# A two-layer transformer on one core: finer first pieces in the first attention, and a second expert layer that adds into the rows of the output

### Which function is being tuned?

```python
x = x + _L0_xattn_ref(_layernorm(x), ctx_1024, ctx_1024, fside, fside, mask_BxS2, fside_SxS2, ...)
x = x + _L0_ffn_ref(_layernorm(x), ...)      # 14 experts, 512 wide, top 2 of each token
x = x + _L1_xattn_ref(_layernorm(x), ctx_1024, ctx_1024, mask_SxS2, ...)
x = x + _L1_ffn_ref(_layernorm(x), ...)      # one shared expert and 8 experts, 1024 wide, top 2 of each token
```

```python
shared = new_gelu(xf @ Wfc_s + bfc_s) @ Wproj_s + bproj_s
for e in range(N_EXPERTS):
    h = new_gelu(xf @ Wfc[e] + bfc[e]) @ Wproj[e] + bproj[e]
    routed = routed + h * gate[:, e:e + 1]
```

### Which lines change?

Two independent parts.

**First attention.** On SP, `load_x(1)` moves ahead of `padu`, `amh` and the first half of `fside`, and `load_w(3)` behind the first four halves of `fside`. On DVE, `ln_scales(1)` moves to the front, and the mask of tiles 1 to 15 is made in four pieces, one for each later group: tiles 1 to 3 after tile 0's minima, and the others in the iterations b = 1, 5 and 9. On POOL, `root(1)` and `normed(1)` move ahead of tile 0's two `bias`.

**Second expert layer.** The shared expert runs on all 16 tiles in its own phase, and SP stores each finished tile of X to the output there. The routing also makes `share`, the weight of each place of each slot; a second instruction per chunk marks it, beside the one for the rows, and `dst` becomes the token's own row of the output (padding places point past its end and are left out by a bound on the index). In `experts`, for each slot, POOL gathers the present rows of the output for the slot's tokens (`get_sums`, after the scatter of the slot before has landed), DVE makes `yb` = (products + bias) * share + rows, and POOL scatters `yb` to the same rows. The shared tiles at the end, the loads, the weighted adds and the stores there are gone. In both expert layers DVE reads the expert's number before it waits for the products.

```diff
-SHARED_FIRST = 14
-ON_DVE = 10
-LOAD_ORDER = (0, 10, 1, 2, 11, 3, 4, 12, 5, 6, 13, 7, 14, 8, 9, 15)
-STORE_ORDER = (0, 1, 10, 2, 11, 3, 4, 12, 5, 13, 6, 7, 14, 8, 9, 15)
...
             load_ctx(0)
+            load_x(1)
             pad = a["mask_BxS2_bf0"].rearrange("b s -> (b s)").rearrange("(o n) -> o n", o=1)
...
             load_fs(0, 0)
             load_w(2)
-            load_x(1)
             load_fs(0, 1)
-            load_w(3)
             load_ctx(1)
             load_fs(1, 0)
             load_fs(1, 1)
+            load_w(3)
...
-                pool.wait_ge(amb_ready, min(b, 1) + 1)
+                pool.wait_ge(amb_ready, group_of(b) + 1)
...
+            root(1)
+            normed(1)
             bias(0, 0)
             bias(0, 1)
-            root(1)
-            normed(1)
...
             ln_scales(0)
+            ln_scales(1)
             tables()
...
-            mask(0, 1, 2)
+            mask(0)
...
-                if b == -1:
-                    mask(1, B, 3)
                 if 0 <= b < len(LN_GROUPS) - 2:
                     ln_scales(b + 2)
+                if b + 3 in [first for first, end in LN_GROUPS[2:]]:
+                    mask(group_of(b + 3))
...
-                if b == -1:
-                    ln_scales(1)
...
                 if b == -1:
+                    mask(1)
                     v_out(0)
...
-        last = dve.tensor_scalar(to[:, i], r["first_row"][:], r["start"][:, j, b + i:b + i + 1],
+        last = dve.tensor_scalar(to[:, i, 0:S], r["first_row"][:], r["start"][:, j, b + i:b + i + 1],
                                   r["code"][:, j, b + i:b + i + 1], ALU.is_equal, ALU.mult)
+        if w12 is not None:
+            last = dve.tensor_scalar(to[:, i, S:2 * S], r["first_row"][:], r["start"][:, j, b + i:b + i + 1],
+                                     w12[:, b + i, j:j + 1], ALU.is_equal, ALU.mult)
...
-    FC, N = moe.FC, SHARED_FIRST
+    FC, N, S = moe.FC, B, moe.slots
...
             load_b2(sp, moe, weights)
+            for b in range(B):
+                sp.wait_ge(y_added, b + 1)
+                sp.dma_start(out[b], c["X"][:, b]).then_inc(c["x_stored"], 16)
...
-                    slot_rows(dve, routing, r, slots_of, inverted, made)
+                    slot_rows(dve, routing, r, slots_of[:, 0:S], inverted, made, summed=True)
+                    dve.tensor_copy(routing["share"][:], slots_of[:, S:2 * S])
...
+            token_sums = out.rearrange("b p d -> (b p) d")
+            sums = [c["X"][:, i] for i in two]
...
+                else:
+                    pool.indirect_dma_start(out=token_sums, out_offset=at_rows, in_=yb[n % 2][:], in_offset=None,
+                                            bounds_check=last_row, oob_is_err=False).then_inc(y_stored[n % 2], 16)
+            def get_sums(n):
+                if n == 0:
+                    pool.wait_ge(c["x_stored"], 16 * B)
+                else:
+                    pool.wait_ge(y_stored[(n - 1) % 2], 16 * ((n - 1) // 2) + 16)
+                pool.indirect_dma_start(out=sums[n % 2], out_offset=None, in_=token_sums, in_offset=bass.IndirectOffsetOnAxis(
+                    ap=routing["dst"][:, n:n + 1].bitcast(U32), axis=0), bounds_check=last_row, oob_is_err=False
+                    ).then_inc(sums_got[n % 2], 16)
...
             for n in range(n_slots):
+                if out is not None:
+                    get_sums(n)
                 if n + AHEAD < n_slots:
                     gather(n + AHEAD)
                 scatter(n)
...
+                    dve.tensor_tensor(yb[par][:], Y[par][:, 0:D], b2, ALU.add).then_inc(biased, 1)
+                    dve.wait_ge(biased, n + 1)
+                    dve.wait_ge(sums_got[par], 16 * k + 16)
+                    dve.scalar_tensor_tensor(yb[par][:], yb[par][:], share, sums[par], ALU.mult, ALU.add
+                                             ).then_inc(y_ready, 1)
```

More of the change, by code:

```diff
@@ L130, in build @@
         expert_w1(alloc(top), moe1, weights)
-        shared_expert(nc, sem, alloc, c, moe1, routing, weights, shared)
+        shared_expert(nc, sem, alloc, c, moe1, routing, weights, shared, out)
         end_phase()
-        experts(nc, sem, alloc, c, moe1, routing, weights, shared, out)
+        experts(nc, sem, alloc, c, moe1, routing, weights, out)
         end_phase()
@@ L1299, in table @@
         "expert": keep("expert", [P, moe.slots], I32),
+        "share": keep("share", [P, moe.slots]),
     }
@@ L1372, in route_buffers @@
         "pad_row": sb("pad_row", [P, S]), "place": sb("place", [P, TOPK, B]), "start": sb("start", [P, TOPK, B]),
-        "row": sb("row", [P, S]), "late": sb("late", [P, S]), "pad": sb("pad", [P, S]),
+        "row": sb("row", [P, S]), "late": sb("late", [P, S]),
     }
+    r["pad"] = r["expf"]
+    return r
 def route_counters(pool, r, iotas_ready):
@@ L1517, in invert_places, with slot_rows @@
     last.then_inc(inverted, 1)
-def slot_rows(dve, routing, r, T, inverted, made):
+def slot_rows(dve, routing, r, T, inverted, made, summed=False):
     dve.wait_ge(inverted, len(place_chunks(r)))
@@ L1529, in slot_rows @@
     dve.wait_ge(made, 2)
-    dve.tensor_tensor(r["pad"][:], r["pad"][:], r["row"][:], ALU.add).then_inc(made, 1)
+    dve.tensor_tensor(r["pad"][:], r["pad"][:], r["late" if summed else "row"][:], ALU.add).then_inc(made, 1)
     dve.tensor_copy(routing["src"][:], r["late"][:])
@@ L1660, in _, with shared_expert @@
             slot_rows(dve, routing, r, T, inverted, made)
-def shared_expert(nc, sem, alloc, c, moe, routing, weights, shared):
-    FC, N = moe.FC, SHARED_FIRST
+def shared_expert(nc, sem, alloc, c, moe, routing, weights, shared, out):
+    FC, N, S = moe.FC, B, moe.slots
     w1, w2 = shared["w1"], shared["w2"]
@@ L1825, in experts @@
         if out is not None:
[L1827 to L1830 removed]
+            token_sums = out.rearrange("b p d -> (b p) d")
+            sums = [c["X"][:, i] for i in two]
+            sums_got, biased = [sem(f"sums_got{i}") for i in two], sem("biased")
         block = stack.enter_context(nc.Block(no_gpsimd_drain=True))
[L1833 to L1849 removed]
         @block.gpsimd
@@ L1868, in _ @@
                 scatter(n)
[L1869 to L1881 removed]
+            for i in two:
+                pool.wait_ge(y_stored[i], 16 * ((n_slots + 1 - i) // 2))
         @block.tensor
@@ L1959, in _ @@
             paired(pe, n_slots, slot)
-            for n in range(n_slots, n_all):
-                slot(n, n % 2, n // 2)
         @block.scalar
@@ L1979, in _ @@
             paired(act, n_slots, slot)
-            for n in range(n_slots, n_all):
-                act.wait_ge(y_done, n - 1)
-                for f in range(FC):
-                    act.wait_ge(hid_done, FC * n + f + 1)
-                    act.activation(hid[n % 2][:, f], HB[f % 4][:, 0:P], moe.act, bias=c["vecT1"][:, 64 + f:65 + f]
-                                   ).then_inc(hid_ready, 1)
-            if out is not None:
-                for b in range(ON_DVE, B):
-                    act.wait_ge(yt_got[b], 16)
-                    for j in two:
-                        act.activation(yt[b][:, j], yt[b][:, j], ACT.Copy, scale=routing["w12"][:, b, j:j + 1]
-                                       ).then_inc(scaled, 1)
         @block.vector
@@ L2012, in slot @@
                     bring_w1(n + 2, par)
-                if upto(n, n_all - 3):
+                if upto(n, n_slots - 3):
                     in_out(n + 2, par)
-                dve.wait_ge(y_done, n + 1)
-                if after(n, 2):
-                    dve.wait_ge(y_stored[par], 16 * k)
                 e = dve.value_load(routing["expert"][0:1, at(n)], min_val=0, max_val=E - 1)
-                dve.tensor_tensor(yb[par][:], Y[par][:, 0:D], weights["b2"][:, bass.ds(e * D, D)], ALU.add
-                                  ).then_inc(y_ready, 1)
+                b2 = weights["b2"][:, bass.ds(e * D, D)]
+                if out is None:
+                    dve.wait_ge(y_done, n + 1)
+                    if after(n, 2):
+                        dve.wait_ge(y_stored[par], 16 * k)
+                    dve.tensor_tensor(yb[par][:], Y[par][:, 0:D], b2, ALU.add).then_inc(y_ready, 1)
+                else:
+                    share = routing["share"][:, at(n)]
+                    dve.wait_ge(y_done, n + 1)
+                    if after(n, 2):
+                        dve.wait_ge(y_stored[par], 16 * k)
+                    dve.tensor_tensor(yb[par][:], Y[par][:, 0:D], b2, ALU.add).then_inc(biased, 1)
[3 more added lines that the diff above has]
+                                             ).then_inc(y_ready, 1)
             in_out(0, 0)
```

107 lines of the change are left out of this document (18 added, 89 removed).

### What does the profiler show before the change?

How to read it: one execution, slowest core, us unless ns; L and a number is a source line. 1 busy time by engine, 2 the same in 40 slices (tenths; PEclk the granted TensorE clock), 3 DMA queues, 4 the chain that set the end, 5 groups by cost and what they waited for, 6 DMA issues and landing times. The chain is left out here.

```text
span 1005.9 us, 25350 instructions
## 1 busy us (share of the span) xinstructions
PE 929.0 (92%) x7420; PEld 834.6 (83%) x7421; DVE 495.2 (49%) x2095; ACT 504.7 (50%) x1434; POOL 412.7 (41%) x543
## 2 busy tenths in 40 slices
PE   4899999798999999489999699998999999999993
PEld 3788888577999999467888599998999999999993
DVE  4788888554333433369999542202323333232315
ACT  1778778233433443269999444442434343343433
POOL 3787875202556555336554420001323333232314
PEclk9899999799999999879999899998999999999997
DMA  9586673295222222334221297000111101111107
GB/s 256 153 269 189 185 215 124 78 332 173 68 72 69 68 73 69 95 113 120 81 80 45 87 377 264 2 11 17 37 37 37 37 31 38 35 37 37 37 17 256
DMA packets 101337, 108.53 MB, mean 108 GB/s; under 512 B 9080, under 2 KB 87562, under 8 KB 101002
## 3 DMA queue, kind: packets, MB, share of 16 engines
q1 hardware_dynamic: 92800, 85.22, 26.5%
q0 software_dynamic: 8064, 22.03, 6.8%
q10 hardware_dynamic: 394, 0.31, 0.1%
HBM read 86.02 MB, written 21.50 MB: 107 GB/s over the span
## 5 line engine op out<-in xcount | busy, mean ns | idle before, releaser
L1927 PEld LDWEIGHTS experts_bank<-xT,wp 128*128 128x128 f32 x1968 | 236.7, 195 | 8.5 <-issue 4.4
L1927 PE MATMUL experts_bank<-xT,wp 128*128 128x128 f32 x1968 | 237.5, 278 | 3.9 <-DVE wp L2007 3.9
L1978 ACT ACTIVATE Hn<-experts_bank,vecT 128x128 f32<-128x128 f32 x312 | 114.5, 367 | 169.0 <-PE experts_bank L1927 148.0
L1859 POOL DMA_INDIRECT token_outputs<-yb,dst x84 | 95.1, 1132 | 215.1 <-DVE yb L2019 215.1
L1538 POOL DMA_INDIRECT rows<-token_rows,src x84 | 90.1, 1073 | 222.6 <-DVE dst L1533 121.4
L1937 PE MATMUL experts_bank<-w,Hn 128*128 x624 | 142.8, 382 | 0.0
L2019 DVE TENSOR_TENSOR yb<-experts_bank,b 128x256 f32<-128x256 f32 x84 | 35.7, 425 | 211.1 <-PE experts_bank L1937 211.1
L2007 DVE COPY wp<-w 128x1024 f32 x123 | 87.7, 714 | 97.3 <-PE experts_bank L1927 96.4
L1937 PEld LDWEIGHTS experts_bank<-w,Hn 128*128 128x128 f32 x624 | 115.6, 190 | 15.8 <-issue 0.2
L1978 ACT ACTIVATE hid<-experts_bank,vecT 128x128 f32<-128x128 f32 x180 | 66.0, 367 | 101.4 <-PE experts_bank L1927 91.8
L1937 PE MATMUL experts_bank<-w,hid 128*128 x360 | 85.0, 380 | 0.0
(11 more groups left out here) (269 smaller groups left out, 1468.6 us busy)
## 6 DMA issues: line engine op xcount, KB each, us to landing
fs<-in_fside_Bx16xSxS_dram SPq DMA_DIRECT2D x32, 512.0 KB, 4.5
w<-in_L_ffn_w_dram SPq DMA_DIRECT2D x28, 512.0 KB, 5.5
w<-in_L_ffn_Wfc_dram SPq DMA_DIRECT2D x8, 1024.0 KB, 13.8
w<-in_L_ffn_Wproj_dram SPq DMA_DIRECT2D x8, 1024.0 KB, 12.8
ctx<-in_ctx_dram SPq DMA_DIRECT2D x32, 128.0 KB, 5.2
token_rows<-Hn SPq DMA_DIRECT2D x32, 128.0 KB, 2.8
keys_values<-WT SPq DMA_DIRECT2D x16, 256.0 KB, 3.7
y<-token_outputs SPq DMA_DIRECT2D x16, 256.0 KB, 3.0
```

Source lines behind the costliest of these rows:

```text
L1859: pool.indirect_dma_start(out=c["yg"], out_offset=bass.IndirectOffsetOnAxis(ap=routing["dst"][:, n:n + 1].bitcast(U32), axis=0), in_=yb[n ...
L1927: last = pe.matmul(HB[f % 4][:, 0:P], piece[:, i, (f % CF) * P:(f % CF + 1) * P], xT[par][:, i], start=(i == 0), stop=(i == DC - 1))
L1978: act.activation(hid[par][:, f], HB[f % 4][:, 0:P], moe.act, bias=bias).then_inc(hid_ready, 1)
```

### How fast was the old version?

| | us |
|---|---|
| median of 3 runs (1004.47, 1008.11, 2417.41) | 1008.11 |
| the profiled execution, its own time | 1007.61 |
| its span, first to last instruction | 1005.9 |
| PE busy | 929.0 (92%) |
| DVE, ACT, POOL busy | 495.2, 504.7, 412.7 |
| first product of the second `experts` phase, to the end of the last slot's | 688.73 to 980.27 |
| last instruction that computes ends | 1002.58 |

### What did the forecast say?

PE sets the pace nearly everywhere, so gains lie where it stands still, near 20 us and behind the last slot. 1007.61 - 7.3 (first attention) - 10.2 (second layer) = 990.1, said as 990 us; range 987.5 to 993, chance 0.52.

### Did it help?

Faster: a run takes 1.3% less time than it did.

The changed kernel takes 992.33 us (median; runs of 990.00, 991.68, 992.97 and 1095.23) beside 1007.37 us of the kernel before on the same chip. The ratio is 0.9866, with a 95% interval of 0.9847 to 0.9885: 13.5 us less, and by the interval 11.6 to 15.4. The runs of 1095.23 and 2417.41 us stand far off; the two medians count them, the ratio doesn't. The medians differ by 15.0 us, inside that interval. Forecast were 990 us and 17.5 us less. The profiled execution of after took 990.00 us (span 988.0).

A forecast was written before the change was run, and what follows sets the result against it.

The forecast's parts named there:

- First attention, -7.3: Start: PE's 6.86 us wait before tile 1's transposes goes; -8.7 us, with 1.45 us returned for the mask at b = 1.
- the low-clock bound: Start: PE's clock stays low, tile 1's work keeps 7.8 us, all three masks are paid; only -2.5 us.
- Two shared tiles, +14.5: Second layer's shared phase: two more tiles at 7.24 us each, where PE is full.
- the store, +0.4: End of the shared phase: SP must first issue the last tile's store, 0.37 to 0.5 us.
- the last slots, -4.0: Last two slots of the second layer: one `up_tile` and two transposes of shared tiles go.
- Behind the last slot, -21.1: End of the second layer: 25.6 us behind the last slot's products become 4.5 us.
- Step 4: Second layer's sum, end: bias add, weighted add, POOL and scatter after PE's end take 4.5 us; -21.1 us.
- The ring, 6.5 us in a slot of 7.31: Second layer's slots: weighted add, scatter and next gather wait in turn; a 6.5 us turn fits with 0.8 to spare.
- Rival A: Second layer's slots: the ring binds from a turn of 7.31 us; 1020 us, or 997 if mild; chance 0.19.
- B: Start gives little: clock stays low and all masks are paid, -2.5 in place of -7.3, 995 us; chance 0.08.
- C: Start gives all, mask at b = 1 hides, and last padding slots land at once; 987 us; chance 0.16.
- D: Start: PE's next wait replaces `xn`, keeping half of the 6.86 us; 994 us; chance 0.05.

### Why was the prediction right, and where it was off?

- **First attention, -7.3.** Right in each step in the profiled execution: no wait at 20.15, tile 1's scores at 25.82 (forecast 26.0), PE at full speed (granted clock 1.00; 5.67 us for tile 1's work; forecast 5.9), DVE's mask at b = 1 paid in full and those at b = 5 and 9 not at all. The mask piece was priced at 1.45 and took 1.07, so the start gave 7.8. That this execution had it is in part luck. The forecast laid the half speed to the idle stretch alone; in four of the eight traced executions with this start it is there without one, and tile 1's work takes 7.6 to 7.7 us, about the 7.8 of the low-clock bound. By its runs the start gives 5.3 us, 3.5 to 7.0.
- **Two shared tiles, +14.5, the store, +0.4, the last slots, -4.0.** Measured +14.5, +0.5, -4.0. The routing's additions, put at nothing, cost nothing that shows: the shared phase takes 13.45 us more from the first `up` to the last `down` (124.59 for 111.14), 14.50 without the 1.05 of its first two `up`, which is two tiles. The 0.3 us for the earlier reading of the expert's number were not measured apart.
- **Behind the last slot, -21.1.** This is the term that failed: 7.8 us, not 4.5, so 3.3 us less gain. Step 4 priced one pass from PE's end to the scatter and let the weighted add follow the bias add at once. It overlooked that the change itself, by taking the shared tiles out, puts the last two `down` back to back, so that the ring of the slot before isn't through: 1.9 us (the kernel without the last gather). The other 1.4 us are POOL's late DMA, which two more DMAs ahead took off the last slot; why it is late isn't known. The forecast's reading that the 25.6 us of before hold little work on PE is wrong, since 10.5 of them are PE's; its sum isn't touched by that.
- **The ring, 6.5 us in a slot of 7.31.** Right: 6.4. Rival A didn't come. Its point of decision, a turn of 7.31, isn't borne out: at 7.36 DVE waits in nearly every slot, and the slots still hold. The forecast had named the slack behind DVE's wait, some 5 us, and didn't count it here.
- **Rivals B, C, D.** Half of B, tile 1's work at half speed, did come in four of eight traced executions, where all of B had a chance of 0.08; its other half, all three masks paid, didn't. C needed the mask at b = 1 to hide and the last DMAs to land at once; the mask was paid, and they land after 2.1 us. D's next wait didn't come: tile 1's transposes start without idle time.
- **The sum.** It started from the profiled execution of before, 1007.61, and took the agreement with the median for enough. Sixteen further runs of before, 1002.99 to 1007.69, have a median of 1005.29, and 2.3 us of the profiled execution are the slow first products told of in the balance. Traced executions of one start differ by up to 3.7 us, as much as the gain's miss of 4.0.

The Trainium skill ("DMA: Bandwidth & Descriptors", section on the anatomy of one GpSimd DMA) puts the fixed part of a DMA at about 2.0 us and the rest at bytes / 436e3. The gathers of the last slots, whose rows are all left out, land after 2.1 us, so the fixed part agrees. For the 128 KB of a full gather an estimate by that page is 2.3 us; the trace has 2.8, so the rows' own share is 0.7 us where the page has 0.3. The turn of 5.7 us estimated from the page fell short of the 6.4 measured.

### What carries over to other kernels?

Where a chain across engines waits for one small early step, move that step and all its inputs forward together, and let the bulk work (here the mask) stand behind: here the new order won 6.2 us and the cutting into pieces 1.2. Trace the start of a kernel more than once: PE's speed there differed between executions of the same start, by up to 3.7 us. A read, add and write of memory rows in each iteration cost nothing here as long as its whole turn fitted in the iteration. Price the last turns apart: there the iterations are shorter, and nothing covers the turn. Where the DMA can add by itself, as in the kernel without a gather, one landing of 3.8 us replaces two of 2.5 and 2.8.

### What did the runs show of the hardware?

A DVE operation and a POOL operation can each stretch to the end of the other. With the mask whole, DVE's timeline has

```profile
15.09 1.31 DVE L674 TENSOR_SCALAR amb<-padu 128x1920 f32<-128x1920 uint8 x1
16.44 4.19 DVE L676 TENSOR_TENSOR amb<-amb,amh 128x1920 f32<-128x1920 f32 x1
...
27.12 1.97 DVE L669 TENSOR_SCALAR nmean<-MV 128x4 f32<-128x4 f32 x1
```

and POOL's

```profile
15.35 3.27 POOL L311 TENSOR_TENSOR fs<-fs,amb 128x1024 f32<-128x1024 f32 x1
...
26.69 2.37 POOL L311 TENSOR_TENSOR fs<-fs,amb 128x1024 f32<-128x1024 f32 x1
```

The first DVE operation takes 3.26 us in the earlier trace rows, beside POOL's 16.10 to 18.45, and 1.31 here, beside a POOL operation from 13.05 to 15.39. Both times it ends 1.01 us after POOL's. POOL's next, at 15.35, then takes 3.27 us in place of 2.34. DVE's second operation, 4.19 us for 2.16 before, ends 2.01 us after that one (18.62 to 20.63). DVE's last, of four elements, takes 1.97 us in place of 0.17 and ends at 29.09, when POOL's ends (29.06). The Trainium skill ("SBUF — State Buffer", section on who interferes with whom) says that the port pair shared by the two is locked for a whole instruction and that a `tensor_scalar` on DVE can need it; these rows agree. A mask's price read from such a row therefore holds some of POOL's time: 512 elements, priced at 1.45 us from the long rows, took 1.07.

The granted clock didn't tell the speed everywhere: over 20.10 to 26.90 it reads 1.00 (PEclk, third from the end) both for the changed kernel and for the one with the mask moved, and PE is busy 6.11 us in both, with 53 products in the one and 28 in the other:

```profile
20.10:26.90 6.80, 6.11 (x53) 4.95 (x51) 4.86 (x22) 6.12 (x19) 6.30 (x6) 1.00 1.12 323
```

```profile
20.10:26.90 6.80, 6.11 (x28) 5.39 (x27) 3.18 (x13) 4.13 (x13) 5.29 (x5) 1.00 1.11 320
```

There the products' own durations have to be read.
